# Layer 1 of a graph network: keys added on VectorE in every second block, row sums added on GpSimd

**Profiler page.** One profiled execution on the slowest core, in us unless ns is written; L12 is line 12 of the kernel. 1 busy time (PEld: TensorE's weight loads), 2 busy tenths in 40 slices (PEclk: granted clock), 3 DMA queues, 4 the chain that ended last, 5 costly groups with the idle time before them and its releaser, 6 DMA issues. The chain is left out here.

```text
span 3472.0 us, 58269 instructions
## 1 busy us (share of the span) xinstructions
PE 2588.0 (75%) x13550; PEld 1988.2 (57%) x13551; DVE 2310.9 (67%) x5425; ACT 1595.9 (46%) x3613; POOL 1812.6 (52%) x1951
## 2 busy tenths in 40 slices
PE   0999994726799999999998257888883358787880
PEld 0999994622366666666666145666662246666660
DVE  5666763555477777777777526767678636666677
ACT  0444441311245555545554146666662346666651
POOL 4777776010334455445553037777770067777740
PEclk9999997868899999999999568788787658878885
DMA  3000000031445565556554035555541155555521
GB/s 109 4 2 2 2 2 2 1 83 38 141 126 159 149 161 154 156 151 160 154 160 111 6 111 138 142 137 136 143 125 34 46 146 142 143 142 139 146 75 37
DMA packets 212767, 348.44 MB, mean 100 GB/s; under 512 B 101684, under 2 KB 144077, under 8 KB 212430
## 3 DMA queue, kind: packets, MB, share of 16 engines
q0 software_dynamic: 91904, 245.16, 27.7%
q1 hardware_dynamic: 120783, 102.38, 10.4%
HBM read 321.49 MB, written 27.81 MB: 101 GB/s over the span
## 5 line engine op out<-in xcount | busy, mean ns | idle before, releaser
L1517 POOL DMA_INDIRECT t_rows<-table_h,t_istage x896 | 853.3, 952 | 266.1 <-issue 250.2
L1103 POOL DMA_INDIRECT b_rows<-table_kv,b_istage x448 | 479.6, 1070 | 390.7 <-PE b_pso L1240 267.8
L1604 PE MATMUL t_pso<-t_rows,t_hot 125*125 125x272 f32 (+1 forms) x1792 | 593.5, 486 | 70.6 <-DVE t_rows L1643 29.5
L1604 PEld LDWEIGHTS t_pso<-t_rows,t_hot 125*125 125x125 f32 x1792 | 399.4, 234 | 167.7 <-issue 72.4
L372 POOL DMA_INDIRECT rotation_list<-r_pstage,r_istage x400 | 399.4, 999 | 119.5 <-issue 111.1
L1165 ACT COPY b_asked<-b_psq 125x512 f32<-125x512 f32 x224 | 131.3, 586 | 472.0 <-PE b_psq L1204 472.0
L511 ACT COPY r_neu<-r_psn 128x384 f32<-128x384 f32 (+2 forms) x448 | 184.3, 419 | 284.6 <-PE r_psn L539 158.3
L1643 DVE TENSOR_TENSOR t_rows<-t_rows,t_psm 125x1056 f32<-125x1056 f32 x224 | 276.8, 1236 | 32.8 <-issue 32.6
L1590 PE MATMUL t_pss<-node_scores,t_hot_t 125*125 x1792 | 271.9, 282 | 32.7 <-ACT t_hot_t L1548 30.1
L1590 PEld LDWEIGHTS t_pss<-node_scores,t_hot_t 125*125 125x125 f32 x1792 | 265.9, 229 | 48.6 <-issue 43.5
L1555 ACT ACTIVATE t_hot<-con_iota,g_dstl 125x125 f32<-125x125 f32 x896 | 280.3, 384 | 0.0
(11 more groups left out here) (381 smaller groups left out, 5153.2 us busy)
## 6 DMA issues: line engine op xcount, KB each, us to landing
t_places<-targets SPq DMA_DIRECT2D x56, 488.3 KB
t_rows<-table_h,t_istage POOLq DMA_INDIRECT x896, 4.2
b_attr<-in_attr_t SPq DMA_DIRECT2D x224, 62.5 KB
b_places<-targets SPq DMA_DIRECT2D x28, 488.3 KB
b_rows<-table_kv,b_istage POOLq DMA_INDIRECT x448, 5.0
table_h<-d_stage SPq DMA_DIRECT2D x50, 132.8 KB
rotation_list<-r_pstage,r_istage POOLq DMA_INDIRECT x400
rotation_list<-l_pad SPq DMA_DIRECT2D x1, 4806.0 KB, 14.2
```

Of the source, the lines that this page charges most:

```text
L1103: pool.indirect_dma_start(out=rows[:, h, s, :], out_offset=None, in_=table, in_offset=bass.IndirectOffsetOnAxis(ap=istage[:, h, s:s + 1], ...
L1517: pool.indirect_dma_start(out=rows[:, r, s, :], out_offset=None, in_=table, in_offset=bass.IndirectOffsetOnAxis(ap=istage[:, r, s:s + 1], ...
L1604: mm = pe.matmul(ps_o[b % 2][0:P, at:at + mw], hot[:, r, b * G + u, :], rows[0:P, r, b * G + u, 0:mw], start=u % PAIR == 0, stop=u % PAIR ...
```

**Starting point.**

| | before |
|---|---|
| time, median of 3 (lowest to highest) | 3472.14 us (3471.96 to 3477.79) |
| the profiled execution's own time | 3473.81 us |
| its span | 3472.0 us |
| TensorE busy (PE) | 2588.0 us, 75% |
| VectorE busy (DVE) | 2310.9 us, 67% |
| ScalarE busy (ACT) | 1595.9 us, 46% |
| GpSimd busy (POOL) | 1812.6 us, 52% |

**Reference program.**

```python
h = jnp.maximum(_layernorm(x, axis=-1), 0.0)
q = (x @ Wq.T + bq).reshape(n, HEADS, OUT_CH)      # 8 heads of 32
k = (x @ Wk.T + bk).reshape(n, HEADS, OUT_CH)
v = (x @ Wv.T + bv).reshape(n, HEADS, OUT_CH)
e = (edge_attr @ We.T).reshape(-1, HEADS, OUT_CH)  # edge_attr: 50000 x 64
k_e = k[src] + e
v_e = v[src] + e
alpha = jnp.einsum('ehc,ehc->eh', q[dst], k_e) / jnp.sqrt(jnp.float32(OUT_CH))
m = jax.ops.segment_max(alpha, dst, num_segments=n)
p = jnp.exp(alpha - m[dst])
s = jax.ops.segment_sum(p, dst, num_segments=n)
w = p / (s[dst] + 1e-16)
out = jax.ops.segment_sum(v_e * w[:, :, None], dst, num_segments=n)
out = out.reshape(n, HC) + (x @ Wskip.T + bskip)
```

**Modification.** In blocks 1 and 3 of a chunk the identity products are left out of PSUM: VectorE adds the edge part to the gathered key, then that sum to the value, and then multiplies the key by the query. VectorE no longer adds sums to `acc`, rescales it or copies the edge parts. ScalarE copies the sums from PSUM into `sums` and the edge parts into `parts`; GpSimd rescales the row at a chunk's start and adds `sums` onto `acc`, each block ahead of the gathers that use its place in the row buffer.

```diff
+    SHIFTED = (1, 3)
...
+        fade, held = sb("fade", [1, 3, H]), sb("held", [P, H])
+        sums = sb("sums", [P, 2, GP, MW])
...
             @block.gpsimd
...
+                def add(c, b, word):
+                    n = c * B + b
+                    ts = node_tiles(nc, word, b)
+                    if b == 0:
+                        first = nc.s_assert_within(word & 31, 0, NT - 1, skip_runtime_bounds_check_because="a count of NT - 1 borders")
+                        old = acc[:, bass.ds(first, 1), 0:MW].rearrange("p a (h c) -> p (a h) c", h=H)
+                        pool_wait(pool, holding, c + 1)
+                        if not known(c, 1):
+                            pool_wait(pool, added, n * GP)
+                        pool.tensor_tensor(old, old, held[:].unsqueeze(2).to_broadcast([P, H, HW]), ALU.mult).then_inc(rescaled, 1)
+                        pool_wait(pool, rescaled, c + 1)
+                    pool_wait(pool, drained, n + 1)
+                    for v in range(GP):
+                        row = acc[:, bass.ds(ts[v], 1), 0:MW].rearrange("p a d -> p (a d)")
+                        if v or b or not known(c, 1):
+                            pool_wait(pool, added, n * GP + v)
+                        pool.tensor_tensor(row, row, sums[:, b % 2, v], ALU.add).then_inc(added, 1)
+
                 def body(c, h):
+                    old = None if known(c, 2) else load_stairs(pool, g, c - 2)
                     pool_wait(pool, staged, c + 1)
                     for b in range(B):
                         if not known(c, 2):
-                            pool_wait(pool, summed, (c - 2) * B + b + 1)
+                            add(c - 2, b, old)
+                            pool.nop(nofuse=True)
...
             @block.scalar
...
+                def lift(c, h, b):
+                    n = c * B + b
+                    act.wait_ge(parted, n + 1)
+                    if b == 0 and not known(c, 2):
+                        act.wait_ge(kept[h], (c - h) * 8)
+                    at = ps_o[0:P, :].rearrange("p (v x) -> p v x", v=GP)[:, :, MW:MW + PAIR * H]
+                    act.copy(parts[:, h, b * G:(b + 1) * G].rearrange("p (v w) h -> p v (w h)", v=GP), at).then_inc(lifted, 1)
+
+                def drain(c, b):
+                    n = c * B + b
+                    act.wait_ge(summed, n + 1)
+                    if b >= 2 or not known(c, 1):
+                        act.wait_ge(added, (n - 1) * GP)
+                    act.copy(sums[:, b % 2], ps_o[0:P, :].rearrange("p (v x) -> p v x", v=GP)[:, :, 0:MW]).then_inc(drained, 1)
...
                     for b in range(B):
-                        here, ahead, hence = (block_at(c, h, b + k) for k in (LEAD, LEAD + 1, 1))
+                        here, ahead, hence, last, kept_back = (block_at(c, h, b + k) for k in (LEAD, LEAD + 1, 1, -1, LEAD - 1))
+                        if last:
+                            drain(last[0], last[2])
+                        if kept_back:
+                            lift(*kept_back)
...
             @block.tensor
...
                 def keys(c, h, b):
                     n = c * B + b
+                    added_here = b not in SHIFTED
                     pe.wait_ge(attrset[b], c * 16 * GP + 16 * GP)
-                    pe.wait_ge(gathered[h * B + b], (c - h) * 8 * G + 16 * G)
+                    if added_here:
+                        pe.wait_ge(gathered[h * B + b], (c - h) * 8 * G + 16 * G)
...
-                            pe.matmul(to(v * PAIR + w), attr[half, b, w * P:(w + 1) * P], we[half], start=True, stop=False)
-                        for v in range(GP):
+                            mm = pe.matmul(to(v * PAIR + w), attr[half, b, w * P:(w + 1) * P], we[half], start=True, stop=not added_here)
+                        for v in range(GP if added_here else 0):
                             u = v * PAIR + w
                             mm = pe.matmul(to(u), ident[0:P, 0:P], rows[0:P, h, b * G + u, 0:D], start=False, stop=True)
...
                         if not known(c, 0) and (b or not known(c, 1)):
-                            pe.wait_ge(added, (c * B + b) * GP)
+                            pe.wait_ge(drained, c * B + b)
...
             @block.vector
...
+                    if b in SHIFTED:
+                        dve.wait_ge(gathered[h * B + b], (c - h) * 8 * G + 16 * G)
+                        dve.tensor_tensor(key, key, k.rearrange("p (u d) -> p u d", u=G), ALU.add).then_inc(used, 1)
+                        dve.wait_ge(used, n + 1)
+                        dve.tensor_tensor(v, v, key.rearrange("p u (h c) -> p u h c", h=H), ALU.add).then_inc(valued, 1)
+                        dve.wait_ge(copied, (n + 1) * GP)
+                        dve.wait_ge(valued, shift_at(c, b))
+                        dve.tensor_tensor(key, key, asked[:, b % 2], ALU.mult).then_inc(multiplied, 1)
...
-                def add(c, h, b, word):
...
-                        dve.tensor_tensor(row, row, ps_o[0:P, v * 512:v * 512 + MW], ALU.add).then_inc(added, 1)
...
-                                dve.scalar_tensor_tensor(old, factor.unsqueeze(2).to_broadcast([P, H, HW]), 1.0, old, ALU.add, ALU.mult).then_inc(rescaled, 1)
...
+                            if not known(e, 1):
+                                dve.wait_ge(rescaled, e)
+                            dve.tensor_scalar(held[:], factor, 1.0, None, ALU.add).then_inc(holding, 1)
```

More of the change, by code:

```diff
@@ L1022, in blend_phase @@
         asked = sb("asked", [P, 2, G, D])
-        score, gap, weight = sb("score", [P, 2, RUN, H]), sb("gap", [P, RUN, H]), sb("weight", [P, RUN, H])
+        score, gap = sb("score", [P, 2, RUN, H]), sb("gap", [P, RUN, H])
+        weight = gap
         parts = sb("parts", [P, 2, RUN, H])
         head, tail = sb("head", [128, P]), sb("tail", [128, P])
-        run, most = sb("run", [128, P]), sb("most", [128, P])
+        run, most = head, tail
         init = sb("init", [128, 2])
@@ L1033, in blend_phase @@
         begins = sb("begins", [1, 2, RUN, H])
-        fade = sb("fade", [1, 3, H])
+        fade, held = sb("fade", [1, 3, H]), sb("held", [P, H])
+        sums = sb("sums", [P, 2, GP, MW])
         ps_k = [psum(f"psk{b}", 512 * GP) for b in range(2)]
@@ L1043, in blend_phase @@
         factor = ps_t[0:P, 392:392 + H]
-        staged, setup, broad, hot_ts, hotset, keyed, askset, copied, used, multiplied, scored = (
-            sem(n) for n in ("staged", "setup", "broad", "hot_t", "hot", "keyed", "askset", "copied", "used", "multiplied", "scored"))
+        staged, setup, broad, hot_ts, hotset, keyed, askset, copied, used, valued, multiplied, scored = (
+            sem(n) for n in ("staged", "setup", "broad", "hot_t", "hot", "keyed", "askset", "copied", "used", "valued", "multiplied", "scored"))
         turned, scanned, rowed, carried, begun, colled, peaked, returned, fading, faded, factored, gapped, weighed = (
@@ L1049, in blend_phase @@
                              "factored", "gapped", "weighed"))
-        distant, mset, summed, added, dv, rescaled = (sem(n) for n in ("distant", "mset", "summed", "added", "dve", "rescaled"))
+        distant, mset, summed, drained, added, dv, rescaled, holding = (
+            sem(n) for n in ("distant", "mset", "summed", "drained", "added", "dve", "rescaled", "holding"))
         gathered = [sem(f"gathered{k}") for k in range(2 * B)]
@@ L1106, in _ @@
                 halves(pool, body)
+                for c in (CHUNKS - 2, CHUNKS - 1):
+                    word = load_stairs(pool, g, c)
+                    for b in range(B):
+                        add(c, b, word)
             @block.sync
@@ L1110, in keep @@
                 def keep(c, h):
-                    sp.wait_ge(parted, (c + 1) * B)
                     sp.wait_ge(lifted, (c + 1) * B)
+                    sp.nop(nofuse=True)
                     sp.dma_start(edge_parts[bass.ds(c, 1)].rearrange("a p x -> (a p) x"), parts[:, h].rearrange("p s h -> p (s h)")).then_inc(kept[h], 16)
@@ L1162, in ask @@
                     if v == 0 and (b >= 2 or not known(c, 1)):
-                        act.wait_ge(used, n - 1)
+                        act.wait_ge(multiplied, n - 1)
                     act.wait_ge(askset, n * GP + v + 1)
                     act.copy(asked[:, b % 2, v * PAIR:(v + 1) * PAIR].rearrange("p u d -> p (u d)"), ps_q[0:P, :]).then_inc(copied, 1)
+                def lift(c, h, b):
[11 more added lines that the diff above has]
+                    act.copy(sums[:, b % 2], ps_o[0:P, :].rearrange("p (v x) -> p v x", v=GP)[:, :, 0:MW]).then_inc(drained, 1)
                 def body(c, h):
@@ L1190, in _ @@
                     ask(0, 0, b, 1)
+                    if b < LEAD - B - 1:
+                        lift(0, 0, b)
                 spans(act, body)
+                drain(CHUNKS - 1, B - 1)
             @block.tensor
@@ L1262, in body @@
                         if not known(c, 0) and (b or not known(c, 1)):
```

(35 more changed lines are left out.)

**Outcome.** Slower: a run takes 7.6% more time than it did.

The kernel became slower: 3737.69 us (median of 8 runs, 3732.07 to 3747.6) against 3472.86 us for the kernel before, run beside it. The ratio is 1.0759 with a 95% interval of 1.0746 to 1.0772.

What follows compares the result with a forecast made beforehand. Layer 1 was taken as bound by TensorE and, just as closely, by the way from sums over gathers to rows. A chunk going from about 34.5 to 37.2 us adds 73 us over some 27 chunks: 3540 us, range 3430 to 3630.

Steps and rivals of the forecast that it cites:

- Two limits lie close together: In layer 1's chunks: TensorE busy 188.18 of 200 us; sums to rows 9.16 us, rows to sums 6.92, two blocks 16.1.
- The copy and the adds put 2.0 to 3.0 us on that way: Ahead of GpSimd's gathers: ScalarE's copy 0.6 us, two adds of 0.43 us to twice that each, plus hand-overs.
- From the rows to the next sums it stays 6.92 us: In the first pair: 6.92 us kept from the old timeline, within a two-block loop growing to 18.1 to 19.1 us.
- The other pair of a chunk lands near 18.7 us: The chunk's other two blocks: about 18.4 us before, giving back 2.3 us of TensorE's work and landing near 18.7.
- VectorE does not bound either way, and TensorE's saving only turns into a wait: Layer 1: VectorE loses 95.6 us of adds, gains one add in 56 blocks; TensorE's 129 us saving becomes waiting.
- Nothing outside layer 1 changes: Rest of the program: not stated; the forecast counted only layer 1's chunks, 73 us more over some 27.

**Why the forecast had the direction and not the size.**

The main cause of the loss is the order of GpSimd's work: each block's adds now stand ahead of the gathers that refill the place of that block, and behind a copy by ScalarE, so the rows come late on a way that sets the pace. With the gathers alone put back ahead of the adds the kernel took 3555.0 us instead of 3737.69, so 183 of the 265 us hang on that order; with the adds moved and all keys still added on TensorE it took 3722.6 us.

The forecast saw this delay. What failed is its sum: it took two things over from the kernel before as they were, how long TensorE takes from the rows to the next sums, and how long gathered rows take to land. A chunk has four blocks; the first pair is the time from the sums of block 0 to those of block 2, the other pair from there to the next chunk's block 0. Means are those between 1100 and 1700 us.

- *Two limits lie close together: TensorE's work, and the way from the sums of a block over GpSimd's gathers to the rows two steps later.* Right for the first pair: with the shifted keys alone (keys added on VectorE in blocks 1 and 3, all else as in the kernel before) it stayed at 16.5 us in the mean (16.4 before), though TensorE had 2.3 us less to do. As a whole the 129 us less TensorE work bought nothing: that kernel took 3540.32 us, slower than before.
- *The copy and the adds put 2.0 to 3.0 us on that way.* Right: in the first pair it was 9.16 us from the end of the sums to TensorE's first product behind the wait for the rows, and 11.97 after, 2.8 us more. An add on GpSimd took 0.74 us (VectorE's had taken 0.43), and 1.35 us where it began while VectorE was in an operation with two operands in SBUF. The Trainium skill, page "SBUF — State Buffer", section "Who interferes with whom", says that such an operation contends with a GpSimd instruction that reads SBUF; the trace agrees, as the long add began inside VectorE's 1.25 us multiplication and ended 0.59 us behind it.
- *From the rows to the next sums it stays 6.92 us.* Wrong, and a term that was held fixed. It took 8.78 us (9.2 in the mean): behind a wait of 5.62 us (5.3 in the mean, 3.4 in the other pair) TensorE's clock was at its lower level, and the granted clock of the stage fell from 0.99 to 0.80. So the first pair came to 20.8 us instead of the forecast 18.1 to 19.1. With eight dummy products, whose results are overwritten, ahead of every such wait this stretch was back at 6.93 us, the first pair took 18.4 us in the mean, as forecast, and the kernel took 3640.44 us, 97 us less.
- *The other pair of a chunk lands near 18.7 us.* Wrong; it took 24.3 us in the mean (9.8 and 14.5; 18.5 before), and this is the largest miss. The forecast moved the gathers later and did not ask what they would then meet: the 488 KB load of the next chunk's places (the edges' target numbers) is issued when VectorE's scans end, 3.57 us behind the last of these gathers before and 0.4 us behind it after. TensorE got the rows 7.6 us after the last gather in the mean, against 4.0 us in the first pair. With that load, and those behind it in SyncE's queue, held back until the rows had landed this pair took 18.2 us and the kernel 3641.0 us, 97 us less, though the first pair then grew by 1.9 us. The Trainium skill, page "DMA: Bandwidth & Descriptors", section "Issuing engines are not separate DMA queues", says that transfers of all issuing engines run on the same 16 DMA engines and interleave; the trace agrees, since with the loads issued by SyncE held back TensorE got these rows 4.1 us after the last of GpSimd's gathers instead of 7.6.
- *VectorE does not bound either way, and TensorE's saving only turns into a wait.* Wrong, and too kind. In one step of each chunk, from the sums of block 2 to those of block 3, TensorE waits for VectorE's scans whatever it does itself: from the end of the one to the start of the other it took 6.74 us before and 6.61 with the shifted keys alone. There TensorE stood idle and its clock fell: the sums took 3.85 us instead of 2.02. With the missing products put back as dummies, so that TensorE did as much as before and VectorE still added the keys, the time fell from 3540.32 to 3480.47 us and the granted clock rose from 0.87 to 0.99 (1100 to 1700 us). Over the kernel before in the same runs the shifted keys alone cost 69 us, with the dummies 13, so about 56 us went with the clock.
- *Nothing outside layer 1 changes.* Not said, but assumed. The rest of the program took 24.9 us more. It goes with VectorE's idle time ahead of one operation of layer 2 (82.9 us against 36.3), which was 74.6 us or more in all five kernels in which GpSimd did layer 1's adds. Layer 2 moved more through the queues that the profile marks as instruction, too (50 packets against 18 in stretches of some 600 us), so the loading of code may be the reason; no run tested it, and the cause stays open.

A chunk thus took about 45 us where 37.2 had been forecast (34.8 before). The 183 us and the two 97 us are not to be added up: the clock falls and the places collide because the rows are late, and each of these runs takes away a part of the others.

**What to carry to other kernels.**

Before work is moved onto an engine that also issues transfers, follow that engine's queue and ask which transfer will stand behind the new work, and whether the buffer that the transfer refills is on the loop that sets the pace; here the same adds cost 183 us less when they stood behind the gathers. A loop with two limits of nearly the same length gains little when one is shortened; here it lost 69 us when TensorE's part was shortened, most of it through the clock that fell where TensorE stood idle. When a transfer moves in time, look for what it will meet there.

**What the runs showed of the hardware.**

- Useless products made the kernel faster, twice: where they replaced removed work (from 69 to 13 us above the kernel before in the same runs) and where they filled a wait (3737.69 to 3640.44 us). Between 1100 and 1700 us the granted clock went from 0.87 to 0.99 in the first case and from 0.80 to 0.95 in the second.
- The clock fell without one long wait: with the shifted keys alone TensorE stood idle for 0.21, 1.43 and 0.43 us in the step, and then ran its sums in 3.85 instead of 2.02 us at a granted clock of 0.50.
- Gathered rows came late when other loads followed close behind: TensorE got them 7.6 us after the last gather in the mean with 488 KB of places, flags and edge attributes issued behind it, and 4.1 us after it with these loads held back.
- Idle time in code that was not changed differed by 46.6 us (36.3 against 82.9 us ahead of one operation of layer 2) between kernels whose earlier code on VectorE, ScalarE and GpSimd differs; the cause is open.
